# Exponentials of 2048 and 1024 columns in turn, in periods of three score tiles

### What does this kernel compute?

```python
xn = layernorm(x)                                   # x: (8, 4096, 1024) f32
q, k, v = (xn @ W.T + b for each of q, k, v)        # 16 heads of 64
attn = softmax(q @ k.T / 8) ; a = (attn @ v) @ Wo.T + bo
f = real(ifft(fft(xn) @ (w_real + i * w_imag))) + bias
out = x + a + f
```

### Which lines change?

After the head, a period is three tiles: one exponential of 2048 columns over two neighbouring PSUM buffers (`ps_two`), and one of 1024 columns over the third (`ps_one`). TensorE issues the pair's scores at the start of a phase, the single tile's in its middle, and half of the phase's items (values, filler slots, sums) after each. The plan deals jobs out by period of three tiles in place of steps of two. `pbuf` holds 12 tiles (NP 6) in place of 10; the buffers of rows (`xh`) go from 6 to 4, loaded 2 rows ahead in place of 4.

```diff
-NP = 5
+NP = 6
+HEAD_TILES = 32
+NPER = (2 * NSTEP - HEAD_TILES) // 3
-SLOTS_A_PHASE = 6.7
-SLOTS_FIRST = 7.4
+SLOTS_FIRST = 4.6
+SLOTS_A_PERIOD = 4.7
+PHASE = 8.0
-Z_SLOTS = 5.0
+Z_SLOTS = 2.0
-CHORE_A_PHASE = 1.2
-NXH = 6
-AHEAD = 4
+CHORE_A_PERIOD = 1.0
+NXH = 4
+AHEAD = 2
...
+def unit_of(u):
+    return (u - HEAD_TILES) // 3
+
+
+def exps_to(u):
+    if u < HEAD_TILES:
+        return u + 1
+    k, i = divmod(u - HEAD_TILES, 3)
+    return HEAD_TILES + 2 * k + (2 if i == 2 else 1)
+
+
+def issued_in(u):
+    return unit_of(u) if (u - HEAD_TILES) % 3 == 2 else unit_of(u) - 1
+
+
...
+            rate = SLOTS_FIRST if c < 512 else SLOTS_A_PERIOD
+            credit = min(credit + rate, PHASE)
...
+            left = PHASE
+            need = max(0, c - 4 - done_v)
+            z_lag = 0 if added(zg) < NST else 2
+            z_due = zg < NG - 1 and 32 * zg + 31 <= c + 1 - z_lag
+            in_use = False
+            if now is None and not z_due:
+                q = pick_from(k)
+                if q is not None and (self.all_of(q[0]) <= left - need or need == 0):
+                    now, at = self._begin(q.pop(0)), 0
+            if now is not None:
+                kind = self.jobs[now]
+                n = self.n_slots(kind) - at
+                items += [("f", now, at + i) for i in range(n)]
+                credit -= n * self.cost(kind)
+                left -= n * self.cost(kind)
+                self._end(now)
+                ended.append(now)
+                ended_at[kind] = k
+                now, in_use = None, True
+            n = c + 2 - done_v
+            if n < 4 and not in_use:
+                n = c + 1 - done_v
+            n = min(n, max(need, int(left)), 31 - done_v % 32 if done_v % 32 < 31 else 32)
+            if n >= 2 or need:
+                for u in range(done_v + 1, done_v + 1 + n):
+                    items.append(("v", u))
+                    self.valued[u] = k
+                done_v += n
+                left -= n
+            if z_due and not in_use and done_v >= 32 * zg + 31:
+                j = self._begin(("Z", zg))
+                self._end(j)
+                self.z_at[k] = j
+                items.append(("z", j))
+                credit -= Z_SLOTS
+                left -= 2 + 2 * (NST - added(zg))
+                if zg >= 56:
+                    o2_from[k + 2] = zg
+                zg += 1
+            elif not in_use and left >= 2:
+                q = pick_from(k)
+                if q is not None:
+                    kind = q[0]
+                    cost = self.all_of(kind)
+                    if cost <= left + 0.01 or left >= 3.9:
+                        q.pop(0)
+                        j = self._begin(kind)
+                        n = self.n_slots(kind)
+                        if cost > left + 0.01:
+                            n = (n + 1) // 2
+                        items += [("f", j, i) for i in range(n)]
+                        credit -= n * self.cost(kind)
+                        if n == self.n_slots(kind):
+                            self._end(j)
+                            ended.append(j)
+                            ended_at[kind] = k
+                        else:
+                            now, at = j, n
...
-    ps = [nc.alloc_psum_tensor(f"pS{i}", [128, 1024], F32).ap() for i in range(3)]
+    ps_two = nc.alloc_psum_tensor("pS01", [128, 2048], F32).ap()
+    ps_one = nc.alloc_psum_tensor("pS2", [128, 1024], F32).ap()
+    ps = [ps_two[:, 0:1024], ps_two[:, 1024:2048], ps_one]
...
-        return u % 2 if u < 2 * NST else (u - 2 * NST + 2) % 3
-
-    def last_user(u):
-        return next(w for w in range(u - 1, -1, -1) if sbuf_of(w) == sbuf_of(u))
+        return u % 2 if u < HEAD_TILES else (u - HEAD_TILES) % 3
...
-                if u == 2 * NST:
+                if u == HEAD_TILES + 2:
+                elif u > HEAD_TILES + 1:
+                    te.wait_ge(s_ex, exps_to(u - 3))
-                    te.wait_ge(s_ex, last_user(u) + 1)
+                    te.wait_ge(s_ex, exps_to(u - 2))
...
-            def step(s):
-                scores(2 * s)
-                scores(2 * s + 1)
-                if s % 2:
-                    for u in range(2 * s - 6, 2 * s - 2):
-                        values(u)
-                elif s in plan.z_at:
-                    sums(plan.z_at[s])
-                for j, i in plan.slots[s]:
-                    filler(j, i)
+            def phase(items):
+                for item in items:
+                    if item[0] == "v":
+                        values(item[1])
+                    elif item[0] == "z":
+                        sums(item[1])
+                    else:
+                        filler(item[1], item[2])
...
-            for s in range(NST, NSTEP):
-                step(s)
+            for k in range(-1, NPER):
+                c = HEAD_TILES + 3 * k
+                if k + 1 < NPER:
+                    scores(c + 3)
+                    scores(c + 4)
+                half = len(plan.phases[k]) // 2
+                phase(plan.phases[k][:half])
+                if k + 1 < NPER:
+                    scores(c + 5)
+                phase(plan.phases[k][half:])
-            for u in range(2 * NSTEP - 4, 2 * NSTEP):
+            for u in range(plan.first_left, 2 * NSTEP):
...
-            def exps(u):
-                s = u // 2
-                if u % 2 == 0 and s >= NP:
+            def wait_weights_free(s):
+                if s >= NP:
+
+            def exps(u):
+                if u % 2 == 0:
+                    wait_weights_free(u // 2)
-                sc.activation(pbuf(s)[:, (u % 2) * 1024:(u % 2 + 1) * 1024], ps[sbuf_of(u)], AF.Exp,
+                sc.activation(weights(u, 1), ps[sbuf_of(u)], AF.Exp,
+                              bias=-LN64, scale=0.125).then_inc(s_ex, 1)
+
+            def exps_two(u):
+                wait_weights_free(u // 2)
+                if u % 2:
+                    wait_weights_free(u // 2 + 1)
+                sc.wait_ge(s_sc, u + 2)
+                sc.activation(weights(u, 2), ps_two, AF.Exp,
...
-            for u in range(30, 2 * NSTEP):
+            for u in range(30, HEAD_TILES):
+            for k in range(NPER):
+                exps_two(HEAD_TILES + 3 * k)
+                exps(HEAD_TILES + 3 * k + 2)
...
-            for s in range(15, NSTEP):
-                for j in plan.done[s]:
-                    if jobs[j][0] == "V" and jobs[j][2] == 0:
-                        v.wait_ge(s_wv, (jobs[j][1] + 1) * 48)
-                    consume(j)
-                if s % NST == 1:
-                    copy_po(s // NST - 1)
-                if s in plan.z_at:
-                    norm(plan.z_at[s])
-                add(s)
-                for c in plan.chores[s]:
-                    chore(c)
+            for k in range(-1, NPER):
+                c = HEAD_TILES + 3 * k
+                for u in range(c, c + 3):
+                    if u % 2 and u > 29:
+                        add(u // 2)
+                for e in plan.chores[k]:
+                    chore(e)
+                for item in plan.phases[k]:
+                    if item[0] == "v" and item[1] % 32 == 31 and item[1] < 2 * NSTEP - 1:
+                        copy_po(item[1] // 32)
+                    elif item[0] == "z":
+                        norm(item[1])
+                    elif item[0] == "f" and item[2] == plan.n_slots(jobs[item[1]]) - 1:
+                        j = item[1]
+                        if jobs[j][0] == "V" and jobs[j][2] == 0:
+                            v.wait_ge(s_wv, (jobs[j][1] + 1) * 48)
+                        consume(j)
```

More of the change, by code:

```diff
@@ L58, in __init__ @@
         self.head = []
-        self.slots = []
-        self.done = []
-        self.chores = []
+        self.phases = {}
+        self.done = {}
+        self.chores = {}
+        self.valued = {}
         self.chore_ord = {}
@@ L135, in job_ready @@
                 cp = kind[1] % 2
-                return chore_at.get(("U", cp, kind[2], 5 if cp else 3), s) < s - 2
+                return chore_at.get(("U", cp, kind[2], 5 if cp else 3), s) < s - 1
             if kind[0] == "D2":
-                return chore_at.get(("W", kind[1], 9), s) < s - 3
+                return chore_at.get(("W", kind[1], 9), s) < s - 2
             if kind[0][0] == "O":
                 need = [("Q", 56), ("Q", 57), ("V", 3, 15), ("K", 7, 1), ("F", 15)]
-                return all(ended_at.get(k, s) < s - 10 for k in need)
+                return all(ended_at.get(k, s) < s - 7 for k in need)
             if kind[0] == "Q" and kind[1] in EARLY_Q:
@@ L152, in chore_ready @@
                 n = 8 * c[1] + c[2]
-                if n >= 9 and ended_at.get(("D2", 2, 1, 1), s) > s - 4:
+                if n >= 9 and ended_at.get(("D2", 2, 1, 1), s) > s - 3:
                     return False
-                if n >= 2 and chore_at.get(("U", *divmod(n - 2, 8), 1), s) > s - 4:
```

(50 more changed lines are left out.)

### What did one profiled run look like?

The page is one execution under the profiler, slowest core; times in us unless marked ns, Lnnn a source line. Parts: engine busy times, 40 slices in busy tenths (PEclk is TensorE's granted clock), DMA queues, the critical chain, the costliest instruction groups (busy, mean ns, idle before and its releaser), DMA issues.

```text
span 2074.3 us, 42118 instructions; the slowest of 8 cores (2067.2 to 2074.3 us)
## 1 busy us (share of the span) xinstructions
PE 1882.3 (91%) x12224; PEld 716.0 (35%) x12224; DVE 1679.2 (81%) x1905; ACT 1962.8 (95%) x2137; POOL 34.0 (2%) x67
## 2 busy tenths in 40 slices
PE   4989888889999999999999999999999999999876
PEld 2533333234443333343333333333433333333321
DVE  5968898897678788778777877887878888888787
ACT  4989999999999999999999999999999999999995
POOL 0000001000000000000000000000000000000000
PEclk9999999999999999999999999999999999999998
DMA  8432003300021211001121121210002322333474
GB/s 208 152 77 42 12 1 62 57 4 1 1 45 42 62 60 33 2 1 35 51 72 52 42 62 57 56 52 11 7 1 42 92 82 92 103 102 123 139 236 148
DMA packets 65973, 130.74 MB, mean 63 GB/s; under 512 B 7776, under 2 KB 8800, under 8 KB 65632
## 3 DMA queue, kind: packets, MB, share of 16 engines
q1 hardware_dynamic: 55440, 110.65, 16.9%
q0 software_dynamic: 9744, 17.31, 5.3%
q10 hardware_dynamic: 576, 0.09, 0.0%
HBM read 99.19 MB, written 46.14 MB: 70 GB/s over the span
## 4 chain that ended last, share of the span: by engine, by line
PE 64%; ACT 12%; issue 11%; DVE 10%; DMA 1%; ACTq 0%; DVEq 0%; SPq 0%; POOL 0%; POOLq 0%
PE pS L541 21%; PE pO L556 19%; ACT pbuf L682 12%; PE pF L520 5%; PE pF L488 4%; PE pF L479 4%; PE pF L465 4%; DVE psum_p L837 3%; PE pF L472 3%; DMA slots<-x 1%; DVE qbuf L730 1%; PE pF L500 1%; PE pF L573 1%; PE pS L543 1%; DVE xnt L751 1%
## 5 line engine op out<-in xcount | busy, mean ns | idle before, releaser
L682 ACT ACTIVATE pbuf<-pS 128x1024 f16<-128x1024 f32 x2048 | 1904.5, 1072 | 63.5 <-PE pS L543 54.0
L837 DVE TENSOR_TENSOR psum_p<-psum_p,pbuf 128x2048 f16<-128x2048 f16 x864 | 1056.6, 1223 | 188.4 <-ACT pbuf L682 170.1
L541 PE MATMUL pS<-qbuf,kbuf 64*128 64x512 f16 x1888 | 634.0, 381 | 76.9 <-ACT pbuf L682 38.9
L543 PE MATMUL pS<-qbuf,kbuf 64*128 64x512 f16 x1888 | 641.0, 385 | 0.0
L556 PE MATMUL pO<-pbuf,slots 128*64 128x512 f16 x2048 | 542.2, 386 | 1.7 <-DVE po_copy L825 1.6
L558 PE MATMUL pO<-pbuf,slots 128*64 128x512 f16 x2048 | 542.6, 386 | 0.0
L541 PEld LDWEIGHTS pS<-qbuf,kbuf 64*128 64x128 f16 x1888 | 154.5, 93 | 568.2 <-issue 559.5
L556 PEld LDWEIGHTS pO<-pbuf,slots 128*64 128x64 f16 x2048 | 184.4, 109 | 281.0 <-issue 178.8
L558 PEld LDWEIGHTS pO<-pbuf,slots 128*64 128x64 f16 x2048 | 185.0, 109 | 0.0
L543 PEld LDWEIGHTS pS<-qbuf,kbuf 64*128 64x128 f16 x1888 | 155.4, 93 | 0.0
L520 PE MATMUL pF<-xnt,slots 128*128 128x512 f16 x496 | 126.2, 382 | 22.3 <-DVE xnt L751 16.6
(11 more groups left out here) (80 smaller groups left out, 1089.6 us busy)
## 6 DMA issues: line engine op xcount, KB each, us to landing
part_scr<-xh SPq DMA_DIRECT2D x112, 256.0 KB, 2.2
slots<-x SPq DMA_DIRECT2D x32, 512.0 KB, 4.6
xh<-x SPq DMA_DIRECT2D x64, 256.0 KB, 3.1
xh<-part_scr SPq DMA_DIRECT2D x60, 256.0 KB, 3.1
xnt<-part_scr SPq DMA_DIRECT2D x52, 256.0 KB, 4.1
out<-xnt SPq DMA_DIRECT2D x52, 256.0 KB, 2.6
out<-xh SPq DMA_DIRECT2D x12, 256.0 KB, 2.9
wkb<-wk POOLq DMA_DIRECT2D x8, 256.0 KB, 6.1
```

What stands on the lines that cost most here:

```text
L541: te.matmul(b[:, 0:512], k[0:64, kc * 128:(kc + 1) * 128], q[0:64, :], start=True, stop=True)
L543: te.matmul(b[:, 512:1024], k[64:128, kc * 128:(kc + 1) * 128], q[64:128, :], start=True, stop=True, tile_position=(64, 0)).then_inc(s_sc, 1)
L682: sc.activation(pbuf(s)[:, (u % 2) * 1024:(u % 2 + 1) * 1024], ps[sbuf_of(u)], AF.Exp, bias=-LN64, scale=0.125).then_inc(s_ex, 1)
L837: v.tensor_tensor(psb(g), psb(g), pbuf(s), ALU.add).then_inc(s_add, 1)
```

### What were the times without the change?

| what | before |
|---|---|
| time, median of 3 | 2076.06 us (2075.69 to 2077.28) |
| profiled execution | 2075.86 us, span of the slowest core 2074.3 us |
| ScalarE busy | 1962.8 us (95%), of it exponentials 1904.5 us (2048) |
| TensorE busy, products | 1882.3 us (91%) |
| VectorE busy | 1679.2 us (81%), of it adds of `psum_p` 1056.6 + 78.3 us |
| ScalarE's idle time before exponentials | 63.5 us, 54.0 of it released by scores |
| granted TensorE clock, cores | 0.995 to 0.996 |
| 600 to 1000 us: ScalarE, TensorE, VectorE busy | 393.63, 376.11, 322.75 us (426 operations of ScalarE) |
| last exponential ends | 2058.2 us (2039.13 + 19.08) |

### What was expected?

ScalarE was taken to set the pace, with TensorE needing as much: 2.64 us a period plus 0.1 for uneven phases; 672 x 2.74 + 144 = 1985 us, between 1925 and 2055, faster with 0.85.

### What happened to the run time?

The kernel now needs 5.1% more time.

The changed kernel takes 2182.65 us (median) where the kernel before takes 2076.67: a ratio of 1.0507, with a 95% interval of 1.0486 to 1.0527. It is 106 us slower; 92 us less had been forecast. One of its four executions, 2295.85 us, fell in a slower state, with a lower granted clock on half of the cores, and counts in no ratio.

The account below looks back on a forecast made before the run.

Parts of the forecast that it names:

- 144 us for the rest: Time outside the 672 periods, by estimate: about 127 us ahead of them and 17 after the last exponential.
- the 17 reckoned: End of the kernel: 17 us estimated to stay after the last exponential at 2058.
- The saving of 158 us: ScalarE: three tiles take 2.54 us in place of 2.78, saving 158 us over 672 periods.
- The wait at the pair's release: ScalarE: next wide exponential 0.85 us after release, single one covers 0.76; about 0.1 us wait a period, giving 2.64.
- 0.1 us for phases of uneven length: TensorE's alternating phases: with two score buffers long ones stall ScalarE, short ones wait; 0.1 us a period, giving 2.74.
- One length for every period: All 672 three-tile periods were taken at 2.74 us each in the sum.
- The strongest way to the other side: TensorE's long phases and ScalarE's waits fall one after the other: 2.95 us a period, about 2126 us; slower given 0.13.

### Why was the prediction wrong?

**What happened, in one place.** The change was to save ScalarE the fixed cost of 672 operations, and there was next to none to save. ScalarE's busy time went from 1962.8 to 1956.7 us. With each exponential of 2048 columns cut back into two of 1024 ("narrow" ones), waits and releases kept, the kernel took 2194.45 us against 2182.65: the width is worth 12 us. Against that stand two costs, measured one by one. Taking two score buffers as a pair (the exponential waits for both score tiles and frees both buffers together) costs 46 us: 2194.45 with the pairs, 2148.92 without them, both with narrow exponentials. Of these, 34 us fall on tiles 512 to 1536 (976.5 against 942.8 us). The new plan and order that the wide form came with costs 73 us: 2148.92, with neither wide exponentials nor pairs, against 2075.76 for the kernel before. 73 + 46 - 12 = 107 us, the measured loss. The 73 us hold the 12 weight tiles and the fewer row buffers too, which no run undid alone.

**Where the sum went wrong.** The forecast of 1985 us was 672 periods of 2.74 us, and 144 us for the rest. Measured, 197 us came on top. In the steady stretch (tiles 512 to 1536) a period took 2.832 us, which is 62 us over 672 periods. The periods outside this stretch took 106 us more than at that length. The time after the last exponential took 32 us more than the 17 reckoned, and the time ahead of the periods 3 less. So two steps failed, and the size of the saving is the smaller one of them in this sum. With 2.832 us the sum would have come to 2047 us, still faster than before. It is the one length for all periods, with the ends as they were, that hid the loss.

**The saving of 158 us: mis-sized; it was some 23.** I took the cost of columns from an operation of 512 columns that held ScalarE 0.58 us until an exponential followed, beside 0.925 us for 1024 columns, and concluded 0.345 us for 512 more columns and 0.235 us of fixed cost. The changed kernel's trace gives the exponential's own line: 0.904 us apart at 1024 columns (in the kernel before), 1.774 at 2048. That is 0.87 us for 1024 columns and 0.034 us of fixed cost, 23 us over 672 wide ones. By that line 512 columns would take 0.47 us, an estimate. (The two operations compared were not the same: one adds a bias to a projection, the other is an exponential.) The wait at the pair's release, 0.05 us a period, eats the saving: 2.727 us for three tiles against 2.712. The trace of before had the warning: one exponential lasts 1.02 us from start to end, yet two in a row last 1.93. The ends overlap already, so most of the cost of an operation that is not columns was hidden.

The Trainium skill (page "ScalarE: Activation LUTs", section "What ACT_TABLE_LOAD costs") gives 186 ns and 0.833 ns a column for an operation with immediate scale and bias, and says that operations back to back overlap by about 93 ns. An estimate from that page is 946 ns apart at 1024 columns and 1799 at 2048, a saving of 93 ns for each wide one, 62 us in all. The trace comes near the slope (0.85 ns a column) and shows an overlap, but a saving of 34 ns; the measurement decides.

**The wait at the pair's release: right in its mechanism, half its size where periods are shortest.** I reckoned 0.85 us from the end of one wide exponential to the start of the next; the trace shows 0.84 (1004.57 to 1005.41), and the single exponential covers it but for 0.05 us (0.953 less 0.904) where I had 0.1. With the true 1.774 us in place of 1.615 the shortest period becomes 1.774 + 0.953 = 2.73 us.

**0.1 us for phases of uneven length: the number fits, in part by luck.** Three periods in a row in the changed kernel were 2.73, 3.02 and 2.72 us from wide start to wide start; the 3.02 holds nine filler slots (products of the jobs dealt out between the tiles), and the next one values. Over tiles 512 to 1536 the mean is 2.83 us (966.8 x 3 / 1024), 0.10 above 2.73; that all of the 0.10 comes of uneven phases is not shown. So the period that I gave as 2.74 was 2.83 in this stretch: 0.16 us more for a wide exponential, and 0.07 less for the single one with its wait. It equals the 2.84 us of before, as a balance: without pairs and with narrow exponentials the new order takes 2.76 us there, and the pairs take that back.

**One length for every period, and 144 us for the rest: wrong, and the larger part of the miss.** I gave all 672 periods one length without a reason from the rows, and kept the ends as they were. The first 96 periods, where the transform's sums and products are made, took 3.53 us each (338.4 / 96), 51 us more than these tiles took before. The new plan deals 360 filler slots into these 288 tiles (the short products counted as half) where the old one dealt 320, and puts the transform's sums on VectorE by tile 290 in place of 360. TensorE's waits for VectorE there grow from 28 to 48 us, its idle time from 36.1 to 63.5 us, and its granted clock falls to 0.94. With the sums spread as before, and begun 15 tiles later, this stage fell from 338.4 to 304.2 us, and the kernel by 17 us. Of these 34 us, 15.5 were won over the first 12 tiles, where in the changed kernel a sum stood 8.83 us for weights that had not come; so the dense plan and the early start both count, and no run parted them.

The end grew from 16.1 to 48.7 us since the plan gives each period at most one new job: 14 output jobs are left over, and go through one PSUM bank one after the other, 2.24 us each. On six banks the kernel took 2159.78 us, 22 us less. What stays open is the 28 us on tiles 1536 to 1920. Of these, 24 remained with narrow exponentials and no pairs, so they belong to the new plan, but no run took them apart. What both repairs give together was not measured either.

**The strongest way to the other side** was named as long phases and ScalarE's waits adding up to 2.95 us in every period, 2126 us. The direction was that. The mechanism was there, but weaker: the pairs cost 0.10 us a period in the steady stretch (34 us over 341 periods), which the new order's gain there made good. The net loss came from the stages ahead of this stretch and behind it, which I had not looked at.

**My own theory during the experiments** also fell short twice. Putting VectorE's copies ahead of its adds won 15 us in the first stage and lost 38 in the steady stretch (2212.16 us). And wide exponentials in the old steps of two tiles took 2449.78 us where I expected 2070 to 2110: there TensorE, once released, had the values of four tiles to multiply before the scores for which ScalarE waited (1.03 us in the wait looked at).

### What carries over to other kernels?

Before making operations wider to save a fixed cost, measure the interval between back-to-back starts of the same operation, not the length of one and not another operation: here the interval was 0.904 us for 1024 columns and 1.774 for 2048, so nearly all of the cost was already hidden. Count what a wider operation ties together: two buffers waited for and freed as one cost 46 us here in an order made for it, and the whole wide form 374 us in one that was not. And when a plan is rewritten, add up its slots by stage and look at what is left at the end: here the first 288 tiles after the head paid 51 us, tiles 1536 to 1920 28 us and the end 33 us, and the steady stretch nothing on balance.

### What did the runs show of the hardware?

The length of an operation on ScalarE is not what it costs in a row of them: exponentials of 1024 columns, 1.02 us each by themselves, start 0.904 us apart, and doubling the columns adds 0.87 us, all but 0.034 of the interval.

TensorE's granted clock fell in stretches where TensorE was left waiting, and the fall then cost on top. After the last exponential, with one job of two products every 2.24 us, it ran at a mean of 0.61 of full speed; two products took 1.01 us in place of 0.59. That is its lower level, 1.2 GHz, for most of the stretch:

```profile
2134.00:2182.00 48.00, 20.60 (x52) 4.09 (x48) 19.31 (x29) 0.00 (x0) 0.00 (x0) 0.61 0.40 145
```

With the same jobs on six banks the clock over the corresponding stretch is 0.90:

```profile
2133.00:2160.00 27.00, 12.93 (x52) 3.31 (x48) 17.57 (x29) 0.00 (x0) 0.00 (x0) 0.90 0.73 257
```

The Trainium skill (page "TensorE: Matmul & The Clock Gate", Part 1) says that the low clock is the default and activity releases it; these two rows agree with that.
